# LayerNorm's factor rsqrt(var + eps) applied behind the matrix products

**Profiler page.** One profiled execution on the slowest core, in us unless ns is written; L12 is line 12 of the kernel. 1 busy time (PEld: TensorE's weight loads), 2 busy tenths in 40 slices (PEclk: granted clock), 3 DMA queues, 4 the chain that ended last, 5 costly groups with the idle time before them and its releaser, 6 DMA issues.

```text
span 198.9 us, 3852 instructions
## 1 busy us (share of the span) xinstructions
PE 178.1 (90%) x923; PEld 144.4 (73%) x924; DVE 121.1 (61%) x257; ACT 82.6 (42%) x145; POOL 117.4 (59%) x217
## 2 busy tenths in 40 slices
PE   0669999999999989999999999999999999999740
PEld 0567988888888867787878787878778787887430
DVE  4976889663755656565666556464656555555860
ACT  3664576393442536344342424252525334141400
POOL 3766676752062667566667675766757577554650
PEclk9999999999999999999999999999999999999996
DMA  5759983540200010101010100101010101101021
GB/s 146 278 129 350 391 280 120 161 109 0 53 2 3 0 53 3 53 0 53 2 53 0 53 12 40 53 0 53 0 53 0 53 3 54 53 0 56 2 105 53
DMA packets 6173, 14.32 MB, mean 72 GB/s; under 512 B 1296, under 2 KB 1296, under 8 KB 6160
## 3 DMA queue, kind: packets, MB, share of 16 engines
q0 software_dynamic: 2560, 8.39, 12.3%
q1 hardware_dynamic: 3600, 5.78, 8.6%
HBM read 9.97 MB, written 4.20 MB: 71 GB/s over the span
## 4 chain that ended last, share of the span: by engine, by line
POOL 26%; issue 20%; PE 12%; ACT 5%; DVE 4%; POOLq 2%; DVEq 0%; ACTq 0%
POOL rs L281 7%; POOL out_rows L314 6%; POOL out_rows_dram L321 5%; ACT h L408 5%; POOL var L278 3%; POOL nm L296 2%; PE ps_y L760 1%; PE ps_y L758 1%; PE ps_y L759 1%; POOL rs_in L288 1%; PE ps_m L789 1%; PE ps_z L760 1%; PE ps_z L759 1%; PE ps_z L758 1%; PE ps_m L790 1%
## 5 line engine op out<-in xcount | busy, mean ns | idle before, releaser
L408 ACT ACTIVATE h<-xs,nm,rs 128x512 f32<-128x512 f32 (+1 forms) x16 | 13.0, 814 | 51.2 <-POOL nm L296 51.2
L758 PE MATMUL ps_z<-ct_hi,hT_hi 128*128 x76 | 30.6, 402 | 0.0
L760 PE MATMUL ps_z<-ct_hi,hT_lo 128*128 x76 | 30.1, 396 | 0.0
L758 PE MATMUL ps_y<-ct_hi,gT_hi 128*128 x72 | 30.0, 417 | 0.0
L759 PE MATMUL ps_z<-ct_lo,hT_hi 128*128 x76 | 30.0, 394 | 0.0
L388 ACT ACTIVATE h<-xs,nm,rs_in 128x512 f32 x19 | 15.6, 820 | 31.3 <-POOL nm L291 31.2
L760 PE MATMUL ps_y<-ct_hi,gT_lo 128*128 x72 | 28.5, 396 | 0.0
L759 PE MATMUL ps_y<-ct_lo,gT_hi 128*128 x72 | 28.4, 394 | 0.0
L304 POOL TENSOR_TENSOR xs<-xs,bias_bc 128x512 f32 (+1 forms) x14 | 18.1, 1291 | 15.9 <-ACT h L408 14.9
L789 PE MATMUL ps_m<-half_sign,h2T_hi 128*128 128x512 f32 x60 | 25.0, 416 | 1.4 <-DVE h2T_lo L600 1.4
L633 DVE TENSOR_TENSOR gu<-ps_z,silu 128x512 f32<-128x512 f32 x19 | 13.1, 692 | 20.3 <-ACT silu L394 20.3
(11 more groups left out here) (166 smaller groups left out, 347.0 us busy)
## 6 DMA issues: line engine op xcount, KB each, us to landing
nat<-in_ctx_w SPq DMA_DIRECT2D x4, 1024.0 KB, 7.5
nat<-in_weight SPq DMA_DIRECT2D x1, 1024.0 KB, 13.4
xs<-in_x,token_of POOLq DMA_INDIRECT x16, 3.8
bias_bc<-in_bias SPq DMA_DIRECT2D x1, 256.0 KB, 12.7
alpha<-alpha_dram SPq DMA_DIRECT2D x1, 256.0 KB, 3.3
out_rows_dram<-out_rows,out_idx POOLq DMA_INDIRECT x14, 2.8
tid<-in_token_ids SPq DMA_DIRECT2D x1, 8.0 KB, 1.6
alpha_dram<-row_abs SPq DMA_DIRECT2D x1, 2.0 KB, 9.8
```

The lines of the kernel that those rows point to most:

```text
L408: a.activation(h2[:], tile_of(xs, j), ACT.Identity, bias=nm2[:], scale=rs2[:]).then_inc(s_h2, 1)
L758: t.matmul(ps[:], hi[:, blk], c_hi, start=(k == 0), stop=False)
L760: last = t.matmul(ps[:], lo[:, blk], c_hi, start=False, stop=(k == KD - 1))
```

**Old kernel.**

| | before |
|---|---|
| device time, median of 3 runs | 200.76 us (200.69 to 202.25) |
| profiled execution, span | 198.9 us |
| TensorE busy | 178.1 us (90%) |
| VectorE busy | 121.1 us (61%) |
| GpSimd busy | 117.4 us (59%) |
| ScalarE busy | 82.6 us (42%) |

**Task.**

```python
def _layernorm(x, axis=-1, eps=1e-05):
    m = jnp.mean(x, axis=axis, keepdims=True)
    v = jnp.var(x, axis=axis, keepdims=True)
    return (x - m) / jnp.sqrt(v + eps)

# _L0_xattn_ref, Wg = Wu = Wd = ctx_2048 (4, 512, 512)
for e in range(E):
    g = jax.nn.silu(jnp.einsum('bsd,fd->bsf', hidden_states, Wg[e]))
    u = jnp.einsum('bsd,fd->bsf', hidden_states, Wu[e])
    y = jnp.einsum('bsf,df->bsd', g * u, Wd[e])
    out = jnp.where((expert_ids == e)[..., None], y, out)

# _L0_ffn_ref
alpha = jnp.mean(jnp.abs(w), axis=tuple(range(1, w.ndim)), keepdims=True)
bw = jnp.where(w >= 0, 1.0, -1.0) * alpha
return jnp.einsum('bsi,oi->bso', x, bw) + bias

# reference
x = x + _L0_xattn_ref(_layernorm(x, axis=-1), itok_BxS_13_99985, ctx_2048, ctx_2048, ctx_2048)
x = x + _L0_ffn_ref(_layernorm(x, axis=-1), L0_ffn_weight, L0_ffn_bias)
```

**Modification.** The factor rs = (var + eps)^-0.5 of a row no longer enters the rows that are transposed. ScalarE writes mean - x, straight from the aggregate. For the first norm the factor, times minus the item's row mask, multiplies z inside Silu's scale and in the gate; for the second it multiplies the sign product together with alpha, and the signs are turned round to make up for mean - x. GpSimd keeps the factors in tables with one column per item or tile, and its operation nm = -mean * rs is gone. Buffers and semaphores for it are gone or widened too (not shown). The constants of the second norm wait for the aggregate only.

```diff
@@ -271,29 +270,29 @@
                     in_offset=bass.IndirectOffsetOnAxis(ap=token_of[:, j:j + 1], axis=0))\
                     .then_inc(s_rows[j] if j < EARLY else s_rows_rest, 16)
 
-            def power(j, mv, var, rs, s_stats, s_var, s_rs, s_used):
-
-                at_least(pool, s_stats, j + 1)
+            def constants1(j):
+
+                at_least(pool, s_stats1, j + 1)
                 waited(pool)
-                g.tensor_scalar(var[:], mv[:, 1:2], EPS, None, ALU.add).then_inc(s_var, 1)
-                pool.wait_ge(s_var, j + 1)
-                at_least(pool, s_used, j)
-                g.tensor_tensor(rs[:], var[:], minus_half[:], ALU.pow).then_inc(s_rs, 1)
-                pool.wait_ge(s_rs, j + 1)
+                g.tensor_scalar(var1[:], mv1[:, 1:2], EPS, None, ALU.add).then_inc(s_var1, 1)
+                at_least(pool, s_rs1_in, j)
+                pool.wait_ge(s_var1, j + 1)
                 waited(pool)
-
-            def constants1(j):
-
-                power(j, mv1, var1, rs1, s_stats1, s_var1, s_rs1, s_h)
-                g.tensor_tensor(rs1_in[:], rs1[:], in_item[:, bass.ds(j, 1)], ALU.mult).then_inc(s_rs1_in, 1)
-                pool.wait_ge(s_rs1_in, j + 1)
+                g.tensor_tensor(rs1[:], var1[:], minus_half[:], ALU.pow).then_inc(s_rs1, 1)
+                pool.wait_ge(s_rs1, j + 1)
                 waited(pool)
-                g.tensor_scalar(nm1[:], mv1[:, 0:1], rs1_in[:], -1.0, ALU.mult, ALU.mult).then_inc(s_const1, 1)
+                g.tensor_tensor(rs1_in[:, bass.ds(j, 1)], rs1[:], in_item[:, bass.ds(j, 1)], ALU.mult)\
+                 .then_inc(s_rs1_in, 1)
 
             def constants2(j):
 
-                power(j, mv2, var2, rs2, s_stats2, s_var2, s_rs2, s_h2)
-                g.tensor_scalar(nm2[:], mv2[:, 0:1], rs2[:], -1.0, ALU.mult, ALU.mult).then_inc(s_const2, 1)
+                at_least(pool, s_rs2, j)
+                at_least(pool, s_stats2, j + 1)
+                waited(pool)
+                g.tensor_scalar(var2[:], mv2[:, 1:2], EPS, None, ALU.add).then_inc(s_var2, 1)
+                pool.wait_ge(s_var2, j + 1)
+                waited(pool)
+                g.tensor_tensor(rs2_of[:, bass.ds(j, 1)], var2[:], minus_half[:], ALU.pow).then_inc(s_rs2, 1)
 
             def add_bias(j):
 
...
@@ -383,15 +382,16 @@
 
             def norm1(j):
                 tile = load(act, item_tile, j, NT - 1)
-                at_least(act, s_const1, j + 1)
+                at_least(act, s_stats1, j + 1)
                 at_least(act, s_hT_ps, j)
-                a.activation(h[:], tile_of(xs, tile), ACT.Identity, bias=nm1[:], scale=rs1_in[:]).then_inc(s_h, 1)
+                a.activation(h[:], tile_of(xs, tile), ACT.Identity, bias=mv1[:, 0:1], scale=-1.0).then_inc(s_h, 1)
 
             def make_silu(i):
                 if fixed(i) and i == 0:
                     act.wait_ge(s_table, 1)
+                at_least(act, s_rs1_in, i + 1)
                 at_least(act, s_z, i + 1)
-                a.activation(silu[:], ps_z[:], ACT.Silu).then_inc(s_silu, 1)
+                a.activation(silu[:], ps_z[:], ACT.Silu, scale=rs1_in[:, bass.ds(i, 1)]).then_inc(s_silu, 1)
 
             def make_gT_hi(i, hi):
                 at_least(act, s_gT_ps, i + 1)
...
@@ -403,9 +403,9 @@
                 a.activation(h2T_hi[:], ps_h2T[:], ACT.Copy).then_inc(s_h2T_hi, 1)
 
             def norm2(j):
-                at_least(act, s_const2, j + 1)
+                at_least(act, s_stats2, j + 1)
                 at_least(act, s_h2T_ps, j)
-                a.activation(h2[:], tile_of(xs, j), ACT.Identity, bias=nm2[:], scale=rs2[:]).then_inc(s_h2, 1)
+                a.activation(h2[:], tile_of(xs, j), ACT.Identity, bias=mv2[:, 0:1], scale=-1.0).then_inc(s_h2, 1)
 
             def body(i):
                 if has(i, NI):
...
@@ -573,7 +573,9 @@
             after("row_at_least")
             step("row_expert", v.tensor_reduce(row_expert[:], over_experts(row_at_least[:]), AX.X, ALU.add))
             after("row_expert")
-            v.tensor_tensor(in_item[:], row_expert[:], item_expert_f[:], ALU.is_equal).then_inc(s_in_item, 1)
+            step("in_item", v.tensor_tensor(in_item[:], row_expert[:], item_expert_f[:], ALU.is_equal))
+            after("in_item")
+            v.tensor_scalar(in_item[:], in_item[:], -1.0, None, ALU.mult).then_inc(s_in_item, 1)
 
             def prep_lo(w, blocks=range(KD)):
                 for k in blocks:
...
@@ -591,7 +593,8 @@
                 waited(dve)
                 v.bn_stats(bn1[:], tile_of(xs, tile)).then_inc(s_bn1, 1)
                 dve.wait_ge(s_bn1, j + 1)
-                at_least(dve, s_const1, j)
+                at_least(dve, s_h, j)
+                at_least(dve, s_var1, j)
                 waited(dve)
                 v.bn_aggr(mv1[:], bn1[:]).then_inc(s_stats1, 1)
 
...
@@ -614,7 +617,8 @@
                 waited(dve)
                 v.bn_stats(bn2[:], tile_of(xs, j)).then_inc(s_bn2, 1)
                 dve.wait_ge(s_bn2, j + 1)
-                at_least(dve, s_const2, j)
+                at_least(dve, s_h2, j)
+                at_least(dve, s_var2, j)
                 waited(dve)
                 v.bn_aggr(mv2[:], bn2[:]).then_inc(s_stats2, 1)
 
...
@@ -624,13 +628,17 @@
                     dve.wait_ge(s_alpha, 16)
                 at_least(dve, s_m, j + 1)
                 at_least(dve, s_out, j)
-                v.tensor_tensor(scaled[:], ps_m[:], alpha2[:], ALU.mult).then_inc(s_scaled, 1)
+                at_least(dve, s_rs2, j + 1)
+                v.scalar_tensor_tensor(scaled[:], ps_m[:], rs2_of[:, bass.ds(j, 1)], alpha2[:], ALU.mult, ALU.mult)\
+                 .then_inc(s_scaled, 1)
 
             def gate(i):
 
                 at_least(dve, s_silu, i + 1)
                 at_least(dve, s_gT_ps, i)
-                v.tensor_tensor(gu[:], ps_z[:], silu[:], ALU.mult).then_inc(s_gu, 1)
+                at_least(dve, s_rs1_in, i + 1)
+                v.scalar_tensor_tensor(gu[:], ps_z[:], rs1_in[:, bass.ds(i, 1)], silu[:], ALU.mult, ALU.mult)\
+                 .then_inc(s_gu, 1)
 
             def add_bias(j):
 
...
@@ -655,7 +663,7 @@
                 if fixed(i) and i == SIGNS - 1:
                     dve.wait_ge(s_nat[WEIGHT], 16)
                     for b in range(KD):
-                        v.tensor_scalar(sign16[:, b], nat[:, WEIGHT, b], 0.0, -0.5, ALU.is_ge, ALU.add)\
+                        v.tensor_scalar(sign16[:, b], nat[:, WEIGHT, b], 0.0, -0.5, ALU.is_lt, ALU.add)\
                          .then_inc(s_sign16, 1)
                     dve.wait_ge(s_ident, 1)
                     v.tensor_copy(ident16[:], ident[:]).then_inc(s_sign16, 1)
...
@@ -702,7 +710,9 @@
 
             for n, (ps, cols) in enumerate(zip((ps_z, ps_gT), COL_HALVES)):
                 dve.wait_ge(s_m, NT + n)
-                v.tensor_tensor(gu[:, cols], ps[:, cols], alpha2[:, cols], ALU.mult).then_inc(s_scaled, 1)
+                dve.wait_ge(s_rs2, NT)
+                v.scalar_tensor_tensor(gu[:, cols], ps[:, cols], rs2_of[:, LAST_TILE:NT], alpha2[:, cols],
+                                       ALU.mult, ALU.mult).then_inc(s_scaled, 1)
                 dve.wait_ge(s_scaled, NT + n)
                 v.tensor_tensor(h[:, cols], xs[:, LAST_TILE * D:][:, cols], gu[:, cols], ALU.add)\
                  .then_inc(s_out_last, 1)
```

More of the change, by code:

```diff
@@ L124, in xattn_ffn @@
         var1, var2 = sb("var1", [P, 1]), sb("var2", [P, 1])
-        rs1, rs2 = sb("rs1", [P, 1]), sb("rs2", [P, 1])
-        rs1_in = sb("rs1_in", [P, 1])
-        nm1, nm2 = sb("nm1", [P, 1]), sb("nm2", [P, 1])
+        rs1 = sb("rs1", [P, 1])
+        rs1_in, rs2_of = sb("rs1_in", [P, NIP]), sb("rs2_of", [P, NT])
         h, h2 = sb("h", [P, D]), sb("h2", [P, D])
@@ L139, in xattn_ffn @@
         s_var1, s_rs1, s_rs1_in = sem("s_var1"), sem("s_rs1"), sem("s_rs1_in")
-        s_const1, s_h = sem("s_const1"), sem("s_h")
+        s_h = sem("s_h")
         s_hT_ps, s_hT_hi, s_hT_lo = sem("s_hT_ps"), sem("s_hT_hi"), sem("s_hT_lo")
@@ L147, in xattn_ffn @@
         s_var2, s_rs2 = sem("s_var2"), sem("s_rs2")
-        s_const2, s_h2 = sem("s_const2"), sem("s_h2")
+        s_h2 = sem("s_h2")
         s_h2T_ps, s_h2T_hi, s_h2T_lo = sem("s_h2T_ps"), sem("s_h2T_hi"), sem("s_h2T_lo")
@@ L175, in xattn_ffn @@
             "shift", "shift_step", "at_least", "item_expert_f", "shift_at", "item_shift", "item_tile_f",
-            "past_end", "item_row", "row_at_least", "row_expert"))}
+            "past_end", "item_row", "row_at_least", "row_expert", "in_item"))}
         WEIGHT = E
```

**After the run.** Change in run time: -3.2%.

The kernel after takes 194.39 us (median of 4 runs, 194.34 to 194.51), against 200.73 us for the kernel before on the same chip. That is 6.3 us less. The ratio estimated from the runs is 0.9675, with a 95% interval of 0.9643 to 0.9707 (the two medians alone give 0.968).

The account below looks back on a forecast made before the run. The prediction took TensorE and GpSimd in lockstep at about 9.33 us per item as the bound, with TensorE alone setting the pace afterwards. 200.8 - 4.7 (loop) - 0.6 (end) = 195.5 us, range 193.3 to 197.6 us.

Parts of the forecast that it names:

- The loop, forecast at 4.7 us: In the loop: 3.4 us of TensorE waits removed plus 1.3 us hidden at transposition ends, 4.7 us saved.
- the listed waits on h2: TensorE's waits for h2 before its transposition into ps_h2T, put at 3.4 us over eight transposes.
- 0.16 us more for each of the eight: Time hidden by the modelled end of a transposition group, about 0.16 us each time, 1.3 us over eight.
- The floor of a round: In the loop after the change, TensorE sets the pace, near 8.9 us per item.
- GpSimd's round, forecast at about 7.3 us: In the loop, GpSimd loses two small operations and its 1.2 us wait for h2, falling to about 7.3 us.
- What releases h2: ScalarE centres straight after the aggregate, without nm and rs_in in the way; GpSimd's round also shortens; no separate size.
- The end, forecast at 0.6 us: In the last tiles, aggregate to h falls from 1.76 to 0.5 us; 0.6 of 1.3 us counted.
- What was added: VectorE's second factor in gate and sign product's scaling; even at twice 0.69 us the gate fits 2.2 us of slack.
- The way to a slower kernel: Register work for loop-number columns on ScalarE, VectorE, GpSimd adds 0.3 us per round: 204 us; chance 0.02 slower by over 1%.

**Why the prediction was right.**

**The main cause.** Before the change h2, the normalized rows of the second norm that TensorE transposes into ps_h2T, could only be written after GpSimd's constants. GpSimd's round took 9.3 us: about 8.05 us of its own (constants, output add, scatter, bias add) and 1.22 us in which it waited for the h2 that its own constants had just released. TensorE needs 8.79 us for an item. So GpSimd came late to its constants in each round, and TensorE stood still ahead of the transposition of h2. One round of the kernel before:

```profile
106.96 0.69 DVE L608 TENSOR_TENSOR xs<-ps_y,xs 128x512 f32 x1 [0.76 <-ACT h L388]
...
108.24 1.10 POOL L321 DMA_INDIRECT out_rows_dram<-out_rows,out_idx  x1 [0.87 <-POOL out_rows L314]
...
108.80 0.18 DVE L619 BATCH_NORM_AGGREGATE mv<-bn 128x2 f32<-128x6 f32 x1 [0.18 <-DVE bn L615]
...
109.42 0.24 POOL L278 TENSOR_SCALAR var<-mv 128x1 f32<-128x1 f32 x1
...
111.00 0.81 ACT L408 ACTIVATE h<-xs,nm,rs 128x512 f32 x1 [3.69 <-POOL nm L296]
...
112.09 1.29 POOL L304 TENSOR_TENSOR xs<-xs,bias_bc 128x512 f32 x1 [1.22 <-ACT h L408]
```

GpSimd is still at the scatter when the aggregate is ready at 108.98 us, and starts var 0.44 us after it (0.21 us in the kernel after). The late GpSimd also delays the aggregate itself, through the first norm: VectorE's addition ahead of it waited 0.76 us for ScalarE's h, which had waited for nm of the first norm. That wait stood 13 times in the kernel before, 10.6 us in all; with the bias add cut to one column it stood once, with 0.2 us. The change removes this: over eleven rounds of the loop TensorE's round fell from 9.285 to 8.785 us, which is 5.5 of the 6.3 us gained (200.73 to 194.39 us). With both norms left as they were and only 1.1 us of other work per round taken from GpSimd (its bias add cut to one column) the kernel took 194.52 us, the same gain within 0.2 us; that shows that the length of GpSimd's round, and with it the late constants, was what TensorE paid for.

**The loop, forecast at 4.7 us.** Right in mechanism and near in size. The forecast took the listed waits on h2 (3.4 us, eight times) and 0.16 us more for each of the eight. Measured were 5.5 us. For the eight the sum is right: their starts lie 4.7 us further behind ps_hT than 0.44 us each. Two more of the eleven rounds had a gap that the list of waits does not show (0.61 and 0.70 us between the two starts), 0.4 us together; only the first round had none to lose (8.76 us long already before). A gap of that size was read as one without waiting: 0.62 us near the end was taken for the spacing when h2 is ready. There h2 was ready at 167.24 us and the transposition began at 167.29 us, so TensorE had waited for it; with h2 early the spacing is 0.44 us. The rest is a small delay behind each wait: the next product began 0.40 to 0.42 us after a transposition that had waited and 0.35 us after one that had not, some 0.6 us in ten rounds, less the 0.3 us by which the rounds grew otherwise (told below). The floor of a round was put near 8.9 us and is 8.79 us; the round before was put at 9.33 us and was 9.285 us in the mean of eleven.

**The head, not in the forecast.** 0.3 us were gained before any loop began, and the forecast had no term for them. The first transposition of all waited for h, and h for GpSimd's nm; h now starts at 14.87 us and not at 15.91 us, and the transposition at 16.46 us and not at 16.78 us. With the second norm's part of the change alone it still began at 16.70 us.

**GpSimd's round, forecast at about 7.3 us.** Right: a round of 8.79 us in which it waited 1.51 us for the aggregate, so 7.27 us of its own. An extra addition of 1.03 us per round on GpSimd moved the kernel after to 194.44 us only, and one of 1.51 us to 194.63 us.

**What releases h2.** The forecast named both things, the earlier start of h2 and the shorter round of GpSimd, and did not say which was needed. In this loop either nearly suffices. With ScalarE again waiting for GpSimd's factor before it centres, the kernel took 194.4 us, no different from the change. With the direct start kept, but GpSimd loaded by 2.04 us per round so that its round was 9.26 us, as long as before, it took 195.13 us: GpSimd fell behind TensorE by more each round, and the loop was over soon after that began to cost (TensorE's rounds were 8.79 us, then 8.93, 8.89 and 9.29 us). Before the change it could not fall behind, because TensorE's next operand stood in its queue. Of the two halves of the change, the second norm's alone gave 194.22 us and the first norm's alone 196.1 us (there GpSimd keeps the second norm's nm and its wait for h2, and its round is 8.92 us, still above 8.79 us). The gains overlap and don't add.

**The end, forecast at 0.6 us.** It gave 0.3 us (a lead of 6.0 us at the third last transposition of h2 and of 6.3 us at the last one and at the end). The last aggregate to h2 shrank from 1.76 us to 0.84 us; it was not 0.5 us because ScalarE was still at h2T_hi, the high part of the tile before. Yet most of those 0.9 us were worth nothing. The kernel after at the end:

```profile
178.27 0.18 DVE L623 BATCH_NORM_AGGREGATE mv<-bn 128x2 f32<-128x6 f32 x1 [0.17 <-DVE bn L618]
...
178.62 0.60 ACT L403 ACTIVATE h2T_hi<-ps_h2T 128x512 fp32r<-128x512 f32 x1 [2.21 <-PE ps_h2T L736]
...
179.11 0.71 ACT L408 ACTIVATE h<-xs,mv 128x512 f32<-128x512 f32 x1
...
179.71 1.27 POOL L313 TENSOR_TENSOR out_rows<-xs,scaled 128x512 f32<-128x512 f32 x1
179.85 2.27 DVE L647 TENSOR_TENSOR xs<-xs,bias_bc 128x512 f32<-128x512 f32 x2
179.99 0.51 PE L799 MATMUL ps_m<-half_sign,h2T_hi 128*128 128x512 f32 x1 [1.41 <-DVE h2T_lo L603]
...
180.57 0.60 PE L736 MATMUL ps_h2T<-ident,h 128*128 128x128 f32 x4
...
181.20 0.60 ACT L469 ACTIVATE gT_hi<-ps_h2T 128x512 fp32r<-128x512 f32 x1 [1.38 <-PE ps_h2T L736]
...
182.05 0.68 DVE L603 TENSOR_TENSOR gT_lo<-ps_h2T,gT_hi 128x512 fp32r<-128x512 f32 x1
```

and the kernel before:

```profile
186.21 0.50 PE L789 MATMUL ps_m<-half_sign,h2T_hi 128*128 128x512 f32 x1 [1.41 <-DVE h2T_lo L600]
...
186.89 0.66 PE L726 MATMUL ps_h2T<-ident,h 128*128 128x128 f32 x4
```

In TensorE's order the last transposition stands behind two sign products of the tile before, and these wait 1.41 us for h2T_lo in both kernels. After the change the last h2 is ready at 179.82 us and lies there for 0.75 us. Before, it was ready at 186.84 us and had held TensorE up only a little: the transposition began 0.35 us behind the product ahead of it, against 0.23 us now. For the second last tile it was 0.39 against 0.23 us. These 0.12 and 0.16 us are the 0.3 us.

VectorE comes a little late to the last split, which writes the low part gT_lo: gT_hi is done at 181.80 us, but VectorE's two bias adds run until 182.1 us. One of them took 1.67 us and the other 0.68 us; the long one began while GpSimd's addition of out_rows was under way, and that addition ended 1.13 us later. The Trainium skill, "SBUF — State Buffer", section "Who interferes with whom", says that a VectorE instruction with two inputs in SBUF contends with a GpSimd instruction that reads SBUF, and that the order of issue decides which of them is held up. The trace agrees: the VectorE one was the second to begin and took 1.0 us longer. This is no reason for the missing 0.3 us, though: in the kernel before the same pair collided (1.50 us for VectorE's, 1.81 us for GpSimd's), and the split began 0.17 us behind gT_hi there and 0.25 us behind it now.

**What was added.** The gate went from 692 to 751 ns, the sign product's scaling from 692 to 750 ns, Silu from 577 to 687 ns. As forecast, none of it shows: TensorE has no wait for any of them in the loop.

**The way to a slower kernel** that was named, register work for the columns picked by the loop's number, did not come: TensorE's rounds are 8.785 us with all of these columns, 8.76 us in the kernel before with the short bias add, which has none of them (from 64.42 to 160.81 us, eleven rounds), and 8.755 us with the second norm's part of the change alone (from 64.49 to 160.79 us). So the first norm's part costs 0.03 us per round, 0.3 us in eleven, and gives back the 0.3 us of the head; this is why the second norm's part alone was no slower than the whole. What the 0.03 us go into was not measured.

**What to carry to other kernels.**

Where two engines go through a loop in lockstep, add up the side engine's round: its own work and every wait that its own result causes (here 8.05 us and the 1.22 us for h2). If that is longer than the main engine's round (8.79 us) and the main engine's next operand stands in the side engine's queue, the side engine sets the pace from the first rounds on. If the operand is released elsewhere, the side engine may fall behind, and sets the pace only when the next semaphore between the two holds (here after some eight rounds); how many rounds that takes decides what it costs. So take unrelated work off the side engine, or take the operand out of its queue. Here one of the two gave nearly the whole gain, and the second added nothing. A late operand is not the same as a long chain: the chain through the side engine's factor was free as soon as that engine was on time.

To read the floor of a gap, look for the same kind of instruction where nothing is waited for; the smallest gap in the stretch at hand may still hold a wait. And before you count what an earlier operand is worth, look at what else stands ahead of its use in the main engine's order.

**What was not expected of the hardware.**

A GpSimd addition of 128x512 floats took 1.28 us in the kernel (xs and bias_bc, or xs and scaled), but 1.03 us with both inputs from one tile that no other engine touches; 800 columns took 1.51 us and 1120 took 2.04 us, about 1.67 ns per column and 0.18 us fixed. Whether the second input or the neighbours make the difference was not measured.

ScalarE's centring with a constant factor took 0.72 us, and 0.82 us when both factor and offset came from a column per row.
